# The fallback's down projection moved into the exchange of rows; the last layer's biases and masked rows carried in padded rows and columns of its matmuls

## The diff under test

Two things are altered, and the order lists of the tail are written anew around them (those lists are left out below). First, the fallback's down projection leaves the head list of TensorE and ScalarE and stands, in four pieces of two tiles, at the start of the tail lists; VectorE's four `fall` pieces go with it. Since the fallback's hidden units then live longer, the fetched rows lie over the experts' down weights instead.

Second, in the last MLP: the biases are loaded into row 32 of `even1` and `even2`, with ones in row 32 of `u_sb` and `low_sb`; the masked rows `even1` are made by one GpSimd multiplication with a mask in place of the single-row DMAs; GELU is one instruction over 512 columns in place of four of 128; the masked columns stand beside the down weights, so that one matmul of 144 columns gives both the output and the low-rank sums, which are then turned by one transpose between two ScalarE copies. `ones3` and `row3` are padded with zeros to 128 partitions.

```diff
 PE_HEAD
-    ... gather:0 rank:2 fbdown:0 up:0 gather:1 rank:3 fbdown:1 down:0 up:1 ...
+    ... gather:0 rank:2 up:0 gather:1 rank:3 down:0 up:1 ...
 PE_TAIL
-    turn3:0 query:0 esum:0:0 ...
-    ... turn5:7 lora:7 low:6 up1:7 down1:6 low:7 down1:7
+    fbdown:0 fbdown:1 fbdown:2 fbdown:3 turn3:0 query:0 esum:0:0 ...
+    ... down1:6 turn5:7 low:6 lora:7 join1:6 up1:7 down1:7 low:7 join1:7
 DVE_TAIL
-    join:0 stat3:0 query:0 eprod:0 ...
+    fall:0 fall:1 fall:2 join:0 stat3:0 fall:3 query:0 eprod:0 ...
 POOL_TAIL
-    ... root5:7 odd:7
+    ... root5:7 even:7 odd:7
...
-        y_got = hid_fb[:, :, :].rearrange("p f t -> p (f t)")[:, 0:2 * NB * D].rearrange(
+        y_got = wd[:, :, :, :].rearrange("p e f d -> p (e f d)")[:, 0:2 * NB * D].rearrange(
...
+            sp.wait_ge(zeroed, 4)
             for i in range(3):
                 sp.dma_start(row3[i:i + 1, :], row_part[:, i, :]).then_inc(row3_ok, 16)
...
-                    for j in range(NL):
-                        n = 1 + 2 * j
-                        sp.dma_start(even1[n:n + 1, t % 2, j, :], xn[n:n + 1, t, :]).then_inc(even1_ok[t % 2], 16)
...
-                    nc.gpsimd.memset(odd2[:, :, :], 0.0)
+                    nc.gpsimd.memset(w1d[:, :], 0.0)
...
                     nc.gpsimd.memset(ones3[:, :], 1.0)
+                    nc.gpsimd.memset(row3[:, :], 0.0).then_inc(zeroed, 1)
...
+                elif name == "even":
+                    t, = a
+                    pool.wait_ge(norm5_ok, t + 1)
...
+                    nc.gpsimd.tensor_tensor(even1[0:LT, t % 2, :, :], xn[0:LT, t, :].unsqueeze(1).broadcast_to(shape),
+                                            ident[0:LT, 1:LT:2].unsqueeze(2).broadcast_to(shape),
+                                            ALU.mult).then_inc(even1_ok, 1)
...
-                    for j in range(FB):
-                        nc.scalar.activation(hid1[:, t % 2, j, :], ps_h1[:, j * P:(j + 1) * P], ACT.Gelu,
-                                             bias=col[:, C_L1B1 + j:C_L1B1 + j + 1]).then_inc(hid1_ok, 1)
+                    nc.scalar.activation(hid1[:, t % 2, :, :].rearrange("p r t -> p (r t)"), ps_h1[:, :],
+                                         ACT.Gelu).then_inc(hid1_ok, 1)
+                elif name == "lowT":
+                    t, = a
+                    act.wait_ge(lowT_ps, t + 1)
...
+                    nc.scalar.activation(lowT[:, t % 2, 0:FB * NL], LOWT, ACT.Copy,
+                                         scale=gate[:, G_SCALE:G_SCALE + 1]).then_inc(lowT_ok, 1)
...
-                    mm(U, xT5[:, t % 2, 1:1 + LT], xT5[:, t % 2, :], start=True, stop=True).then_inc(u_ps, 1)
+                    mm(U, xT5[:, t % 2, 1:P], xT5[:, t % 2, :], start=True, stop=True).then_inc(u_ps, 1)
...
-                    for r in range(FB):
-                        pe.wait_ge(hid1_ok, FB * t + r + 1)
-                        last = mm(LOW, odd2[:, t % 2, r * FB * NL:(r + 1) * FB * NL], hid1[:, t % 2, r, :],
-                                  start=(r == 0), stop=(r == FB - 1))
-                    last.then_inc(low_ps, 1)
-                elif name == "down1":
...
                     for r in range(FB):
-                        mm(Y5, hid1[:, t % 2, r, :], w1d[:, r, :], start=(r == 0), stop=False)
-                    mm(Y5, ones3[:, :], row3[:, R_L1:R_L1 + D], start=False, stop=False)
+                        last = mm(ps_y[:, 0:WD], hid1[:, t % 2, r, :], down_and_odd(t % 2)[:, r, :], start=(r == 0),
+                                  stop=(r == FB - 1))
+                    last.then_inc(lowT_ps, 1)
+                elif name == "low":
...
+                    nc.tensor.transpose(LOW, lowT[:, t % 2, :], ident[:, :]).then_inc(low_ps, 1)
+                elif name == "join1":
...
-                    mm(Y5, low_sb[:, t % 2, :], even2[:, t % 2, :], start=False, stop=True).then_inc(y_ps, 1)
+                    nc.tensor.matmul(Y5, low_sb[:, t % 2, :], even2[:, t % 2, :], start=False, stop=True,
+                                     skip_group_check=True).then_inc(y_ps, 1)
```

More of the change, by code:

```diff
@@ L27 @@
 NWORK = 3
+WD = D + FB * NL
+ONE_ROW = 32
 INV_SQRT_D = float(D) ** -0.5
@@ L39 @@
 C_W, C_U, C_LNG, C_LNB, C_B1 = 0, 1, 2, 3, 4
-C_L1B1 = C_B1 + NF * FB
-C_B2 = C_L1B1 + FB
+C_B2 = C_B1 + NF * FB
 NCOL = C_B2 + NE
@@ L45 @@
 NSMALL = 4 * D + NE
-R_KV, R_Q, R_O, R_L1, R_FB = 0, 2 * D, 3 * D, 4 * D, 5 * D
-NR = 6
+R_KV, R_Q, R_O, R_FB = 0, 2 * D, 3 * D, 4 * D
+NR = 5
 NROW = NR * D
@@ L63 @@
     mix:0 mix:1 kv:0 kv:1 mix:2 kv:2 mix:3 turn:0 prep kv:3 logits:0 turn:1 logits:1 fbup:0:0 turn:2 logits:2 fbup:0:1
-    turn:3 logits:3 fbup:0:2 fbup:0:3 rank:0 fbup:1:0 rank:1 fbup:1:1 fbup:1:2 fbup:1:3 gather:0 rank:2 fbdown:0 up:0
-    gather:1 rank:3 fbdown:1 down:0 up:1 back:0 gather:2 rank:4 down:1 up:2 back:1 gather:3 rank:5 down:2 up:3
+    turn:3 logits:3 fbup:0:2 fbup:0:3 rank:0 fbup:1:0 rank:1 fbup:1:1 fbup:1:2 fbup:1:3 gather:0 rank:2 up:0
+    gather:1 rank:3 down:0 up:1 back:0 gather:2 rank:4 down:1 up:2 back:1 gather:3 rank:5 down:2 up:3
     back:2 gather:4 rank:6 down:3 up:4 back:3 gather:5 rank:7 down:4 up:5 back:4 gather:6 down:5 up:6 back:5 gather:7
@@ L73 @@
     split:2 yout:0 onehot:3 low:2 rank:4 elig:5 onehot:4 split:3 yout:1 low:3 rank:5 elig:6 onehot:5 split:4 yout:2
-    low:4 rank:6 elig:7 onehot:6 split:5 yout:3 low:5 rank:7 onehot:7 split:6 yout:4 low:6 slots split:7 fall:0 yout:5
-    low:7 fall:1 fall:2 yout:6 fall:3 yout:7 weights
+    low:4 rank:6 elig:7 onehot:6 split:5 yout:3 low:5 rank:7 onehot:7 split:6 yout:4 low:6 slots split:7 yout:5
+    low:7 yout:6 yout:7 weights
 """)
@@ L92 @@
-    esum:6:1 up1:3 eback:6 down1:2 vsum:5:0 vsum:5:1 turn5:4 low:3 wo:5 esum:7:0 var:5 lora:4 esum:7:1 up1:4 eback:7
-    down1:3 vsum:6:0 vsum:6:1 turn5:5 low:4 wo:6 var:6 lora:5 down1:4 up1:5 vsum:7:0 vsum:7:1 turn5:6 low:5 wo:7
-    var:7 lora:6 down1:5 up1:6 turn5:7 lora:7 low:6 up1:7 down1:6 low:7 down1:7
+    fbdown:0 fbdown:1 fbdown:2 fbdown:3 turn3:0 query:0 esum:0:0 turn3:1 esum:0:1 query:1 eback:0 esum:1:0 esum:1:1
+    turn3:2 eback:1 query:2 vsum:0:0 vsum:0:1 wo:0 var:0 esum:2:0 esum:2:1 eback:2 vsum:1:0 vsum:1:1 turn3:3 turn5:0
@@ new lines @@
+    wo:1 query:3 lora:0 var:1 up1:0 down1:0 low:0 esum:3:0 join1:0 esum:3:1 turn3:4 vsum:2:0 eback:3 vsum:2:1
+    query:4 turn5:1 turn3:5 wo:2 query:5 lora:1 var:2 up1:1 esum:4:0 down1:1 esum:4:1 low:1 vsum:3:0 eback:4
+    vsum:3:1 join1:1 turn5:2 wo:3 esum:5:0 var:3 esum:5:1 turn3:6 lora:2 eback:5 query:6 up1:2 down1:2 vsum:4:0
+    vsum:4:1 low:2 turn5:3 wo:4 join1:2 lora:3 var:4 esum:6:0 up1:3 esum:6:1 eback:6 vsum:5:0 turn3:7 vsum:5:1
+    query:7 down1:3 wo:5 turn5:4 var:5 lora:4 low:3 esum:7:0 up1:4 esum:7:1 join1:3 eback:7 vsum:6:0 vsum:6:1
@@ L95 @@
+    down1:4 turn5:5 wo:6 low:4 lora:5 var:6 join1:4 up1:5 vsum:7:0 vsum:7:1 turn5:6 down1:5 wo:7 lora:6 low:5 var:7
+    up1:6 join1:5 down1:6 turn5:7 low:6 lora:7 join1:6 up1:7 down1:7 low:7 join1:7
 """)
 DVE_TAIL = in_order("""
-    join:0 stat3:0 query:0 eprod:0 join:1 stat3:1 query:1 eprod:1 join:2 soft1:0 stat3:2 soft2:0 vprod:0 join:3
-    soft1:1 query:2 eprod:2 stat4:0 soft2:1 vprod:1 stat3:3 x3:0 join:4 soft1:2 query:3 eprod:3 stat4:1 soft2:2
-    vprod:2 stat3:4 x3:1 join:5 soft1:3 query:4 eprod:4 soft2:3 vprod:3 stat3:5 stat4:2 join:6 x3:2 soft1:4 query:5
@@ L100 @@
-    eprod:5 soft2:4 vprod:4 stat4:3 out:0 stat3:6 x3:3 join:7 soft1:5 query:6 eprod:6 soft2:5 vprod:5 stat4:4 out:1
-    stat3:7 x3:4 soft1:6 query:7 eprod:7 soft2:6 vprod:6 stat4:5 out:2 x3:5 soft1:7 out:3 soft2:7 vprod:7 stat4:6
-    out:4 x3:6 stat4:7 x3:7 out:5 out:6 out:7
+    fall:0 fall:1 fall:2 join:0 stat3:0 fall:3 query:0 eprod:0 join:1 stat3:1 query:1 eprod:1 soft1:0 join:2 soft2:0
+    vprod:0 soft1:1 stat3:2 soft2:1 query:2 eprod:2 stat4:0 vprod:1 x3:0 soft1:2 join:3 stat3:3 soft2:2 vprod:2
@@ L103 @@
+    query:3 eprod:3 stat4:1 join:4 stat3:4 x3:1 join:5 stat3:5 soft1:3 out:0 query:4 eprod:4 soft2:3 stat4:2 vprod:3
+    x3:2 query:5 eprod:5 soft1:4 out:1 join:6 stat4:3 stat3:6 soft2:4 vprod:4 x3:3 soft1:5 query:6 eprod:6 soft2:5
+    stat4:4 vprod:5 x3:4 join:7 stat3:7 out:2 soft1:6 query:7 eprod:7 soft2:6 stat4:5 vprod:6 x3:5 soft1:7 out:3
+    soft2:7 vprod:7 stat4:6 out:4 x3:6 stat4:7 x3:7 out:5 out:6 out:7
 """)
 ACT_TAIL = in_order("""
-    turn3:0 turn3:1 ecopy:0 exp:0 ecopy:1 turn3:2 exp:1 vcopy:0 turn3:3 square:0 ecopy:2 norm5:0 exp:2 vcopy:1
@@ L106 @@
[L106 to L110, removed]
+    fbdown:0 fbdown:1 fbdown:2 fbdown:3 turn3:0 turn3:1 ecopy:0 exp:0 ecopy:1 turn3:2 exp:1 vcopy:0 square:0 ecopy:2
@@ new lines @@
+    exp:2 norm5:0 vcopy:1 turn3:3 turn5:0 square:1 lora:0 up1:0 lowT:0 low:0 ecopy:3 turn3:4 norm5:1 exp:3 vcopy:2
+    turn3:5 turn5:1 square:2 lora:1 up1:1 lowT:1 ecopy:4 low:1 norm5:2 vcopy:3 turn5:2 square:3 exp:4 ecopy:5
+    turn3:6 lora:2 up1:2 lowT:2 exp:5 norm5:3 vcopy:4 low:2 turn5:3 square:4 lora:3 up1:3 ecopy:6 norm5:4 turn3:7
```

(119 more changed lines are left out.)

23 lines of the change are left out of this document (5 added, 18 removed).

## What the kernel has to compute

```python
# mixture of experts: tokens over an expert's capacity take the fallback MLP instead
y_fb = jax.nn.gelu(xf @ fw1 + fb1, approximate=False) @ fw2 + fb2
...
    y = jnp.where(overflow[:, None], y_fb, y)
    h = jax.nn.gelu(xf[idx] @ W1[e] + b1[e], approximate=False)
    y_e = h @ W2[e] + b2[e]
    y = y.at[idx].add(y_e * (w_e[idx] * valid)[:, None])
# last MLP: 16 tokens of the sequence itself give low-rank terms m1, m2
lt = jax.lax.dynamic_slice_in_dim(x, LORA_TOKEN_INDEX, LORA_DIM, axis=1)
even = lt[:, ::2, :]
odd = lt[:, 1::2, :]
m1 = (even[:, :4, :, None] * odd[:, :4, None, :]).reshape(Bx, Hx, Dx)
m2 = (even[:, 4:, :, None] * odd[:, 4:, None, :]).reshape(Bx, Dx, Hx)
h = jnp.einsum('bsd,hd->bsh', x, W1) + scale * jnp.einsum('bsd,bhd->bsh', x, m1) + b1
h = jax.nn.gelu(h, approximate=False)
out = jnp.einsum('bsh,oh->bso', h, W2) + scale * jnp.einsum('bsh,boh->bso', h, m2) + b2
```

## The kernel as it stood

| what | us |
|---|---|
| time, median of 3 runs (lowest, highest) | 230.09 (229.71, 230.17) |
| the profiled execution: its time | 229.97 |
| the profiled execution: its span | 228.2 |
| PE busy | 182.2 (80%) |
| DVE busy | 146.3 (64%) |
| ACT busy | 97.0 (42%) |
| POOL busy | 62.8 (28%) |

### Its profile

How to read it: one execution, slowest core, us unless ns; L and a number is a source line. 1 busy time by engine, 2 the same in 40 slices (tenths; PEclk the granted TensorE clock), 3 DMA queues, 4 the chain that set the end, 5 groups by cost and what they waited for, 6 DMA issues and landing times.

```text
span 228.2 us, 3670 instructions
## 1 busy us (share of the span) xinstructions
PE 182.2 (80%) x1208; PEld 140.9 (62%) x1208; DVE 146.3 (64%) x438; ACT 97.0 (42%) x223; POOL 62.8 (28%) x112
## 2 busy tenths in 40 slices
PE   0362995389999999999911769679889999999975
PEld 0351583235887777777600658578678988978764
DVE  1989768657241866655322679998979999862201
ACT  4142314866243445554600011126655758665241
POOL 4784414500000000000007864463322413212200
PEclk9997589557999999999985575979999999999999
DMA  6302891000000110110011110000000000000001
GB/s 219 109 0 84 310 394 41 3 1 0 3 0 0 33 29 29 29 32 29 23 34 46 29 45 24 11 23 15 0 0 5 13 2 15 12 3 12 12 11 27
DMA packets 9426, 9.75 MB, mean 43 GB/s; under 512 B 2618, under 2 KB 6208, under 8 KB 9408
## 3 DMA queue, kind: packets, MB, share of 16 engines
q1 hardware_dynamic: 8896, 8.47, 11.3%
q0 software_dynamic: 512, 1.05, 1.8%
HBM read 7.64 MB, written 1.84 MB: 42 GB/s over the span
## 4 chain that ended last, share of the span: by engine, by line
PE 64%; DVE 14%; DMA 6%; POOL 5%; ACT 4%; issue 4%; SPq 3%; POOLq 0%; ACTq 0%; DVEq 0%
PE ps_mix L1071 7%; PE ps_work L1140 6%; PE ps_mix L1122 5%; PE ps_logit L1092 4%; PE ps_turn L1092 4%; PE ps_work L1059 4%; PE ps_work L966 3%; PE ps_work L967 3%; PE ps_work L968 3%; PE ps_rank L1179 3%; PE ps_work L1198 3%; POOL rstd L391 3%; PE ps_rank L1175 2%; PE ps_logit L1189 2%; PE ps_work L981 2%
## 5 line engine op out<-in xcount | busy, mean ns | idle before, releaser
L410 POOL DMA_INDIRECT hid_fb<-y_rows,index x16 | 18.0, 1125 | 79.3 <-DMA y_rows<-y_sb 75.4
L391 POOL TENSOR_TENSOR rstd<-ve,minus_half 128x1 f32<-128x1 f32 (+2 forms) x29 | 19.2, 663 | 50.3 <-DVE ve L658 25.2
L1071 PE MATMUL ps_mix<-onehot,xh 128*128 128x320 f16 (+1 forms) x64 | 16.1, 286 | 0.0
L1071 PE MATMUL ps_mix<-onehot,xl 128*128 128x320 f16 (+1 forms) x64 | 15.9, 286 | 0.0
L1006 PE MATMUL ps_mix<-ident,fwd 128*128 128x128 f32 x16 | 5.7, 356 | 10.7 <-DVE bwd L684 10.7
L555 ACT ACTIVATE hid<-ps_work,col 128x320 f32<-128x320 f32 x32 | 14.2, 532 | 0.0
L1179 PE MATMUL ps_rank<-u_sb,even 128*128 128x128 f32 x64 | 12.7, 280 | 1.9 <-DMA even<-xn 1.8
L790 DVE TENSOR_SCALAR onehot<-iota_s,slot 128x320 f16<-128x320 f16 (+1 forms) x64 | 13.7, 290 | 0.0
L798 DVE CAST xg<-ps_mix 128x320 f16<-128x320 f32 x8 | 3.9, 490 | 14.8 <-PE ps_mix L1071 14.8
L1175 PE MATMUL ps_rank<-xT,w1u 128*128 128x128 f32 x64 | 12.7, 280 | 0.0
L627 ACT ACTIVATE ctxT_sb<-ps_rank,col 128x128 f32<-128x128 f32 x32 | 9.1, 369 | 5.8 <-PE ps_rank L1179 5.6
(11 more groups left out here) (207 smaller groups left out, 516.2 us busy)
## 6 DMA issues: line engine op xcount, KB each, us to landing
w_stage<-w_up SPq DMA_DIRECT2D x9, 256.0 KB, 5.3
wd<-w_down SPq DMA_DIRECT2D x9, 256.0 KB, 5.5
y_rows<-y_sb SPq DMA_DIRECT2D x8, 128.0 KB, 1.8
even<-xn SPq DMA_DIRECT2D x64, 0.5 KB, 1.7
ctxT_sb<-ctxT SPq DMA_DIRECT2D x1, 512.0 KB, 3.6
x<-x_in SPq DMA_DIRECT2D x1, 512.0 KB, 4.1
out<-x SPq DMA_DIRECT2D x8, 64.0 KB, 1.6
sw<-small SPq DMA_DIRECT2D x1, 260.0 KB, 4.9
```

Source lines behind the costliest of these rows:

```text
L391: nc.gpsimd.tensor_tensor(rstd[:, i, a:b], ve[:, i, a:b], minus_half[:, 0:b - a], ALU.pow).then_inc(root_step if shifted else rstd_ok[i], 1)
L410: nc.gpsimd.indirect_dma_start(out=y_got[:, i, t, :], out_offset=None, in_=y_rows[:, :], in_offset=bass.IndirectOffsetOnAxis(ap=index[:, i ...
L1071: last = mm(ps_mix[k][:, 0:SEEN[t]], part[:, t, :], onehot[:, e % 2, t, 0:SEEN[t]], start=(n == 0), stop=(n == NB - 1))
```

## On the chip

The edit saved 7.6% of the run time.

The changed kernel takes 212.81 us, median of four runs (212.18 to 213.41), where the kernel before took 230.13 us beside it. The ratio is 0.9245, with a 95% interval of 0.9212 to 0.9279: about 17.3 us less. The time lies just under the range of the forecast (213.5 to 222.5), and the gain is 5 us larger than forecast. The profiled execution has a span of 211.7 us, 16.5 less than before.

What follows compares the result with a forecast made beforehand. TensorE was taken to bound the experts' stage and VectorE the tail's first tiles. The terms 9.8 - 0.6 - 1.6 + 2.5 + 2 + 1.5 - 1.3 = 12.3 us gave 217.8 us, 8 times in 10 between 213.5 and 222.5.

Steps and rivals of the forecast that it cites:

- 9.8 less 0.6: Experts' stage: removing the fallback's down projection ends it about 9.8 us earlier, less some 0.6 us waiting for gathered tokens.
- a longer clearing at the start: Start of the kernel: the longer clearing was to give back 0.3 us.
- the tail would start 1.6 us late: Exchange of rows: four fallback pieces of about 2.5 us each need 10 us in an 8.6 us gap, delaying the tail.
- the sum of 12.3 us: Whole kernel: all gains and losses of the forecast together, giving 217.8 us.
- The step on the clock: First tail tiles: TensorE no longer rests, so full clock instead of 0.66 was to win 2.5 us.
- the 1.5 net of the forecast: Tail: 2.5 us won by the clock, less about 1 us for GpSimd's new multiplication and two extra copies.
- The step that VectorE bounds the tail: Tail's first tiles: VectorE, already busy 9.59 of 10 us with no attention work removed, limits the clock's gain to 2.5 us.
- TensorE's backlog: Behind VectorE's last product: the shorter last MLP was to save about 2 us of TensorE's remaining work.
- 1.5 for the single-row DMA: Last tile: no longer waiting for the DMA that took 1.65 us on the chain was to save 1.5 us.
- The strongest way to the other side: Tail: extra steps hold up each of eight tiles by some 1.6 us, 13 us, ending near 231 us; slower had chance 0.04.

## Afterwards

### Why the prediction was too cautious

The main cause of the gain was forecast: the experts' stage is bound by TensorE, and the fallback's down projection leaves it for an exchange in which TensorE stood idle. The move alone, in the kernel before, measured 220.76 us against 229.26, a gain of 8.5 us: the experts' stage (from the first gather to the last result turned back) went from 60.88 to 51.82 us, 9.06 less, and the exchange (from there to the tail's first transpose) lost 1.07 of it. For the experts the forecast had 9.8 less 0.6 for the first up projection's wait for its gathered tokens, 9.2 in all. The second cause was not forecast: zeros behind the bias rows, a gain of 5.6 us alone. Both together gained 13.0 us, and the whole change 17.3.

The step that failed is the price of the padded bias rows. The forecast put them down as a longer clearing at the start, a loss of 0.3 us, and it took the fallback's pieces into the exchange at the length they had before, 2.5 us each, so that the tail would start 1.6 us late. In fact the first gather came 2.06 us earlier (up to 3.33 in other runs with padded rows) and the exchange grew by only 0.09 us, because the pieces took 2.0 us each. These two terms account for 3.9 us of the 4.2 us by which the profiled span beat the sum of 12.3 us; by the medians the surplus is 5.0. With the padding alone, the kernel before fell from 229.26 to 223.65 us; with the padding alone taken out of the changed kernel, the time rose from 212.81 to 216.91 us. A bias row on 3 partitions between full blocks made a fallback tile 1.25 us long, on 128 partitions 1.00 us. With heights of 32 and 64 partitions it stayed at 1.25, and two thin rows side by side took 2.19 us for the pair of tiles instead of 2.49. So TensorE pays about 0.25 us for leaving the full height and coming back, at full clock. In the traces neither the thin row's weights nor the next products' weights begin to load before their own matmul does; at 128 partitions they begin 0.11 and 0.05 us ahead of it.

The Trainium skill's page "TensorEngine Tiling (Array Packing)" says under "Key Properties" that changing the tiling mode drains TensorE. The traces here agree if a weight block of 64 partitions or fewer counts as another mode, with 0.25 us for the way there and back.

At the start the same pause counts more. GpSimd's clearing did make the bias rows land later, as forecast, and the first keys and values start at 21.69 instead of 21.23 us. But the first four blocks, at half clock, take 4.40 us instead of 5.87, and matmuls of 0.27 us, which took 0.42 just before, appear at 27.63 in place of 29.89 us: TensorE was granted full clock earlier (with the padding alone, such a matmul starts at 26.30; why it rose earlier was not tested). The two blocks that follow take 0.54 and 0.55 us instead of 0.74 and 0.84.

The step on the clock was wrong too. TensorE was to rest no more and the first tiles to run at full clock, for 2.5 us. The pieces in the exchange did run at 1.00, but behind them VectorE was busier (9.00 of 11 us, TensorE 6.87), and the granted clock was 0.84 there and 0.70 later, from 134 to 144 us. Nor did full clock pay there in the one run that shows it: the kernel with bias rows of other heights in the exchange has the same tail, was granted 1.00 from 124 to 144 us, and began its tail 0.5 us earlier (112.95 for 113.44), yet VectorE's last product ended at 192.61 us in it and at 192.64 in the changed kernel. From the first transpose to VectorE's last product the change won 2.00 us, and the move alone 1.35; what these consist of stays open, and that they are near the 1.5 net of the forecast (2.5 less 1 for the new GpSimd operation and the copies, a loss that no row priced) is luck.

The step that VectorE bounds the tail held: that stretch stayed at 79.20 us of 81.20, though TensorE's work in it shrank. The last MLP paid behind it, as forecast: from VectorE's last product to the end it takes 19.06 us where it took 22.54, 3.48 less, and the forecast had put 2 for TensorE's backlog and 1.5 for the single-row DMA. That the figures agree is in part luck: padding the bias rows of the kernel before, its last MLP and its DMA left as they were, already took 1.28 us off that stretch, and the forecast had no term for it. With the bias rows back on 3 partitions the changed kernel still took 19.05 there, because in its last MLP the biases ride in other matmuls and no thin row is left. With the move and the padding but the old last MLP, the stretch was 21.24 us, 2.2 longer, and the time 216.25, 3.4 us above the changed kernel. How much of that is the tail's new order, how much the DMA and how much the matmuls, stays open.

The strongest way to the other side that the forecast named did not come about: GpSimd's new operation and the extra copies did not hold up each tile by 1.6 us, since the tail as a whole got shorter.

### What to carry to other kernels

Before pricing a small matmul by its own length, look at the start of its weight load: if it begins together with its matmul, and the next load together with the next matmul, the neighbours pay too, and padding the operand with zeros to full height may pay (here 5.6 us of 229.26, for one more clearing). Where full height can't be had, put the small ones side by side (here 0.30 us less for two). And when work is moved from a saturated stage into a gap, check the gap with the work's new length: at 10 us the tail started 1.1 us later, at 8.0 it fitted.

### What the runs showed of the hardware that was not expected

Weight blocks of 3, 32 and 64 partitions cost TensorE the same 0.25 us for leaving the full height and coming back at full clock; a row of 128 adds only the 0.06 us from its own start to the next products' (1.00 us a tile instead of 1.25). Whether 65 to 127 partitions do too was not tried, nor whether blocks of few columns pay (the 8 and 16 columns of the last MLP before were widened in the same change).

VectorE was slower where GpSimd's new operation met its work. Two lines of the changed kernel's timeline:

```profile
188.93 1.03 POOL L498 TENSOR_TENSOR even<-xn,ident 8x512 f32<-8x512 f32 x1 [0.58 <-ACT xn L629]
...
189.12 1.13 DVE L940 TENSOR_TENSOR pr<-pr,rs 128x256 f32<-128x256 f32 x1
```

VectorE's multiplication took 1.13 us beside GpSimd's, and ended 0.29 us behind it, where its mean before was 0.425. Over the tail, the means of four of VectorE's groups rose (the product of `src` from 1227 to 1311 ns, that of `fwd` from 1221 to 1260, the normalising one from 425 to 526, the first addition from 356 to 426), by 294 ns in sum, times eight tiles 2.4 us; the two other products fell by 26 ns. With the move and the padding but the old last MLP, without the new operation, the four means are 1222, 1220, 424 and 348. That run also has the old order of the tail, so the operation itself was not tested alone, and how much of the 2.4 us reached the time is not shown.
